# A graph network on one core: the gating graph in blocks of 32 chunks, twenty tiles of experts beside it, and the second biases on VectorE

## The chip, the core and the metric

The kernel is one program on one core of a Trainium2 chip. Its engines are called by their names in the profile: PE (TensorE, matmuls, with PEld for its weight loads), DVE (VectorE), ACT (ScalarE), POOL (GpSimd) and SP (SyncE, which issues most DMAs). The metric is the device time of the whole program in microseconds (us). Lower is better.

## The reference, cut to what matters

Four layers are applied one after the other to `x`, 3125 rows of 256 numbers in float32 (25 tiles of 128 rows, the last one partly filled), each added to `x`:

```
x = x + two graph attention convolutions(layernorm(x))        # 50000 edges, 8 heads, then 1
x = x + top-two expert network(layernorm(x))                  # gates from a graph attention of their own
x = x + relation attention(layernorm(x))                      # 50000 edges
x = x + eight-expert network(layernorm(x))
```

The change is in the second layer and, for one detail, in the fourth:

```
h = (x @ W_gat)                                # 16 numbers a row: 4 heads of 4
e = leaky_relu(a_src[src] + a_dst[dst])        # 32768 edges and the self loops, over the first 2048 rows
alpha = softmax of e over the edges of one dst
agg = sum of h[src] * alpha                    # then a layernorm, a mean over heads: 4 scores a row
top two of 4 scores -> softmax -> gate g
for e in 4 experts:  out += g_e * (gelu(x @ W1[e] + b1[e]) @ W2[e] + b2[e])     # 256 -> 512 -> 256
```

The expert outputs don't depend on the gates: only their weighted sum does. In the fourth layer each of 8 experts has two hidden layers of 256 and an output layer with bias `bo[e]`; all eight are weighed and summed.

## The kernel before, in words

**The gating attention** (names with `t_`, `fused_attention`) works on edges that were sorted by destination earlier, beside the second convolution. 128 edges are a chunk, four chunks a quad, and `g.block` chunks a block; for this graph (`g2`) a block has 16 chunks. The 32768 edges and one partly filled chunk for each of 16 tiles make 272 chunks: 17 blocks of 4 quads. POOL gathers one chunk's rows at a time by an indirect DMA (L2447); `rows` holds two blocks. SP loads the destination lanes of a quad (L2459), two quads ahead at most. For every quad DVE marks one-hot rows (`mark`, L2316) and PE expands the destination scores with them (`expand`, L2523). When a block is spread and gathered, its softmax chain runs (`softmax` on DVE, `turn_scores` on PE): scores added (L2352), leaky relu (L2356), a transpose on PE (L2548), scans on DVE (L2342), small transposes for what crosses a row (L2553, L2557), a correction (L2380), a transpose (L2562), a subtraction (L2385), Exp on ACT (L2498), a last transpose (L2567), and a copy of the weights on ACT (L2500). Only then are the block's rows weighed on DVE (L2328), summed by matmul with a one-hot (`sum_quad`, L2541) and added into the accumulator of their tile (L2338). These sums are done quad by quad in the next round of the loop, beside the expansion of the next block; PE's sum of a quad waits until DVE has added the quad before.

**Experts beside it** (`ExpertsBeside`, names with `t_a_beside`): the outputs of 12 of the 25 tiles are computed in this stage, four tiles and one expert (an item) in four quads: PE makes the hidden layer in the first two quads (L855), ACT applies Gelu (L875), PE makes the output in the other two (L865), and DVE copies two tiles at a time to `f_y` (L881), after the fourth quad.

**After the attention** the sums of tiles that lie in several blocks are merged: `EXTRA = g.blocks - 1` is 16 extra slots, and five loops of DVE run over them one by one (L2688, L2692, L2701, L2707, L2719). Then come the layernorm and the top-two gates (L2918 to L2950).

**`experts`** is called for the second layer (`f_e`) and for the fourth (`l_e`). A block of its own adds the second biases first: the gates are transposed on PE (L2983), copied by ACT (L2994), multiplied with the biases on PE (L2987) and added to `xs` by DVE (L3000), tile by tile. Then PE runs the experts of the tiles that are left, in blocks of four tiles (L3053 hidden, L3065 output; 13 tiles in `f_e`, 25 in `l_e`), ACT applies the activation (L3086), and DVE adds output times gate to `xs` (L3103). In `f_e` DVE first weighs the 12 ready tiles in one loop (L3111).

## Time and profile before

| what | us |
|---|---|
| median of three timed runs | 4052.83 (4049.97 to 4054.46) |
| the profiled execution | 4052.09 |
| its span, from the first to the last instruction | 4050.1 |
| gating attention | 1570 to 2060 |
| merge of slots, layernorm, gates | 2060 to 2101 |
| biases of `f_e` | 2101 to 2129 |
| experts `f_e` | 2129 to 2312 |
| biases of `l_e` | 3488 to 3516 |
| experts `l_e` | 3516 to 4036 |

Times on the profile's axis count from the start of the span. A stage ends when its last engine does, so a stage's length is what counts, and a busy engine within it only where another one waits for it. The granted clock of PE has two levels, 1.00 (2.4 GHz) and 0.50 (1.2 GHz); a value between is a mean over a stretch.

### The profile page before, as it was taken

The page shows a single profiled execution, that of the slowest core. Times are in us where ns is not written, and L with a number is a line of the kernel's source. Part 1 is how long each engine was busy: PE and PEld are TensorE (multiplying, and loading weights), DVE is VectorE, ACT ScalarE, POOL GpSimd, SP SyncE. Part 2 cuts the span into 40 slices and gives each one's busy share as a digit, 9 for nine tenths or more (in the row PEclk, how much of TensorE's full clock was granted, in tenths as well). Part 3 has the DMA queues.
Part 4 walks back from the last instruction along what each step waited for, and adds up shares of the span by engine and source line. Part 5 has one row for each costly group of instructions (what it writes and reads, how often), then busy time and mean ns, then how long its engine had stood idle before and what let it go on. Part 6 is the DMA issues. An engine that isn't in the chain of part 4 may idle for free. (4 is left out here: it accounts for less than half of the span.)

```text
span 4050.1 us, 48966 instructions
## 1 busy us (share of the span) xinstructions
PE 2640.7 (65%) x11175; PEld 1676.4 (41%) x11176; DVE 2322.4 (57%) x6339; ACT 1140.4 (28%) x2912; POOL 1809.8 (45%) x1878
## 2 busy tenths in 40 slices
PE   0345656336656527777549876887846863899998
PEld 0233434134334315455426642333324542555655
DVE  5467878747766573333443157888877998311111
ACT  0233434125545513444312100000003430222233
POOL 1177777337777733545600006777736962000000
PEclk9877877667877866777559985555558996699999
DMA  1555555135546513111200018999946750200000
GB/s 43 120 132 132 132 131 129 15 101 131 132 114 134 121 33 73 25 22 24 31 1 1 16 65 277 347 348 342 350 153 190 219 163 18 52 1 0 0 0 32
DMA packets 353207, 440.57 MB, mean 109 GB/s; under 512 B 96404, under 2 KB 294358, under 8 KB 353038
## 3 DMA queue, kind: packets, MB, share of 16 engines
q0 software_dynamic: 82688, 223.62, 20.5%
q1 hardware_dynamic: 247054, 194.57, 16.4%
q10 hardware_dynamic: 23296, 20.46, 1.7%
q8 instruction: 66, 1.08, 0.1%
q14 instruction: 103, 0.84, 0.1%
HBM read 363.82 MB, written 74.66 MB: 108 GB/s over the span
## 5 line engine op out<-in xcount | busy, mean ns | idle before, releaser
L2447 POOL DMA_INDIRECT c_a_rows<-table,g_src_col x832 | 807.7, 971 | 430.5 <-issue 237.3
L1044 POOL DMA_INDIRECT r_a_rows<-table,r_a_slot x416 | 395.6, 951 | 556.6 <-DVE r_a_slot L956 426.5
L2541 PE MATMUL c_a_psA<-c_a_rows,c_a_onehot 128*128 128x273 f32 (+1 forms) x1664 | 517.9, 449 | 89.7 <-ACT c_a_rows L2480 64.1
L1073 PE MATMUL r_a_psE<-r_query_parts,r_a_onehotT 128*128 x1248 | 342.1, 413 | 143.2 <-DVE r_store L1000 97.3
L2338 DVE TENSOR_TENSOR c_agg<-c_agg,c_a_psA 128x273 f32 (+1 forms) x832 | 355.3, 427 | 103.0 <-PE c_a_psA L2541 69.7
L2541 PEld LDWEIGHTS c_a_psA<-c_a_rows,c_a_onehot 128*128 128x128 f32 x1664 | 322.7, 214 | 209.0 <-ACT c_a_rows L2480 113.2
L2447 POOL DMA_INDIRECT t_a_rows<-table,g_src_col x272 | 257.8, 948 | 257.6 <-PE t_a_psA L2541 120.6
L2470 ACT ACTIVATE c_a_onehot<-iota,g_lane_col 128x128 f32<-128x128 f32 x832 | 265.7, 390 | 295.3 <-PE c_a_psA L2541 281.2
L3103 DVE SCALAR_TENSOR_TENSOR xs<-l_e_psY,l_gate,xs 128x256 f32 (+1 forms) x200 | 83.6, 477 | 436.7 <-PE l_e_psY L3065 436.7
L1370 POOL TENSOR_TENSOR r_c_rows<-r_c_rows,r_store 128x256 f32<-128x256 f32 x312 | 232.3, 773 | 108.8 <-DMA r_c_rows<-spill 107.5
L3086 ACT ACTIVATE l_e_hidden<-l_e_psH,l_bias,l_scale 128x512 f32<-128x512 f32 (+1 forms) x224 | 162.7, 731 | 377.4 <-PE l_e_psH L3053 377.0
L1436 PE MATMUL r_c_psA<-r_c_rows,r_c_onehot 128*128 128x261 f32 x832 | 213.2, 399 | 64.5 <-DVE r_c_onehot L1447 28.2
L1073 PEld LDWEIGHTS r_a_psE<-r_query_parts,r_a_onehotT 128*128 128x128 bf16 x1248 | 121.4, 120 | 212.4 <-issue 159.3
L1436 PEld LDWEIGHTS r_c_psA<-r_c_rows,r_c_onehot 128*128 128x128 f32 x832 | 151.7, 192 | 125.8 <-DVE r_agg L1460 76.8
L3053 PE MATMUL l_e_psH<-l_xT,l_w 128*128 (+2 forms) x448 | 182.5, 553 | 0.9 <-PEq L2978 0.8
L3053 PE MATMUL l_e_psH<-l_e_hidden,l_w 128*128 128x512 f32 (+1 forms) x448 | 181.1, 547 | 0.0
L3065 PE MATMUL l_e_psY<-l_wo,l_e_hidden 128*128 128x256 f32 x800 | 180.7, 379 | 0.0
L2328 DVE TENSOR_TENSOR c_a_rows<-c_a_rows 128x256 f32<-128x256 f32 x416 | 170.2, 420 | 3.4 <-ACT c_a_rows L2500 3.4
L1312 ACT ACTIVATE r_b_val<-r_b_ps 104x512 f32<-104x512 f32 x4 | 2.4, 597 | 601.1 <-PE r_b_ps L1272 601.1
L2523 PE MATMUL c_a_psE<-c_node_parts,c_a_onehotT 128*128 x832 | 96.9, 186 | 113.2 <-DVE c_a_onehotT L2316 110.7
L1460 DVE TENSOR_TENSOR r_agg<-r_agg,r_c_psA 128x261 f32 x416 | 159.7, 422 | 16.9 <-PE r_c_psA L1436 13.9
L3065 PEld LDWEIGHTS l_e_psY<-l_wo,l_e_hidden 128*128 128x128 f32 x800 | 151.5, 190 | 38.2 <-issue 10.3
(614 smaller groups left out, 4632.5 us busy)
## 6 DMA issues: line engine op xcount, KB each, us to landing
spill<-r_a_rows SPq DMA_DIRECT2D x104, 512.0 KB
r_c_rows<-spill SPq DMA_DIRECT2D x104, 512.0 KB, 4.9
c_a_lanes<-g_lane_rows SPq DMA_DIRECT2D x208, 128.0 KB, 3.3
c_a_rows<-table,g_src_col POOLq DMA_INDIRECT x832
r_a_lanes<-g_lane_rows ACTq DMA_DIRECT2D x104, 128.0 KB
t_a_lanes<-g_lane_rows SPq DMA_DIRECT2D x68, 128.0 KB, 3.0
r_a_kinds<-g_type_rows ACTq DMA_DIRECT2D x104, 64.0 KB
r_a_rows<-table,r_a_slot POOLq DMA_INDIRECT x416
```

The lines of the kernel that those rows point to most:

```text
L1044: nc.gpsimd.indirect_dma_start(out=rows[:, b, k, :], out_offset=None, in_=table[:, :], in_offset=bass.IndirectOffsetOnAxis(ap=slot[:, b, k ...
L1073: last = nc.tensor.matmul(psE[:, h, n, i * NV:(i + 1) * NV], onehotT[:, h, k, :], nodes_flat[:, bass.ds(tiles[k] * (PARTS * NV) + part * N ...
L1370: last = nc.gpsimd.tensor_tensor(per_head, per_head, store_flat[:, bass.ds((q * K + k) * W, heads)].unsqueeze(2) .broadcast_to([P, heads, ...
L1436: nc.tensor.matmul(ps[:, (K * b + k) % BANKS, 0:AW], onehot[:, b, k, :], weighted, start=True, stop=True).then_inc(summed, 1)
L2328: nc.vector.tensor_tensor(per_head, per_head, mine[:, width:width + H].unsqueeze(2) .broadcast_to([P, H, width // H]), ALU.mult).then_inc( ...
L2338: nc.vector.tensor_tensor(place, place, psA[:, n % BANKS, 0:RW], ALU.add).then_inc(added, 1)
L2447: nc.gpsimd.indirect_dma_start(out=rows[:, q % RQ, k, 0:width + H], out_offset=None, in_=table[:, :], in_offset=bass.IndirectOffsetOnAxis( ...
L2470: nc.scalar.activation(onehot[:, q % RING, k, :], c.iota[:, :], ACT.Abs, bias=g.lane[:, chunk:chunk + 1], scale=-1.0).then_inc(measured, 1)
L2541: nc.tensor.matmul(psA[:, n % BANKS, 0:RW], onehot[:, q % RING, k, :], rows[:, q % RQ, k, :], start=True, stop=True).then_inc(summed, 1)
L3053: last = nc.tensor.matmul(psA[:, banks[layer] + m, 0:tiles * P], weights[:, e, k, m * P:(m + 1) * P], src, start=(k == 0), stop=(k == inpu ...
L3065: last = nc.tensor.matmul(psB[:, e % 2, t // 2, (t % 2) * D:(t % 2 + 1) * D], bufs[-1][:, e % 2, k, t * P:(t + 1) * P], last_w[:, e, k, :] ...
L3086: nc.scalar.activation(bufs[layer][:, e % 2, m, 0:tiles * P], psA[:, banks[layer] + m, 0:tiles * P], func, bias=bias[:, e, m:m + 1], scale ...
```

## The change

The gating graph gets blocks of 32 chunks (`Graph("g2", ..., 32)`). The number of chunks is now rounded up to a block: 288 chunks, 72 quads, 9 blocks of 8 quads, and 8 extra slots.

An item of four tiles and one expert is cut into 8 pieces: parts 0 to 3 make a quarter of the hidden layer each, parts 4 to 7 the output of one tile each. 20 tiles make 160 pieces, 18 a block: 13 go to the block's 8 quads (one or two each) and 5 to the spots of the softmax chain: two ahead of the first transpose, one behind it, one behind the transposes of the carries, one behind the transpose of the maxima. The last 8 of the 20 tiles don't fit beside the rest in SBUF: DVE writes them two at a time to `leaving`, SP stores that to DRAM (16 stores), and the next write waits for the store before it. They are loaded back in two DMAs when `experts` begins. DVE adds the second bias where it copied before (`b2` is now loaded spread over the partitions).

In `experts` the bias block is gone. DVE adds bias times gate for a block's tiles before it waits for the item's matmuls; this holds for `l_e` too. The ready tiles are weighed one expert at a time inside the first block. `f_e` has 5 tiles left: one whole block and one tile. In the second convolution, the sort for this graph makes its own row of chunk numbers by an `iota` on POOL, ahead of the first gather.

```diff
-        self.chunks = -(-(edges // P + tiles) // (RING * QUAD)) * (RING * QUAD)
+        self.chunks = -(-(edges // P + tiles) // block) * block
...
+    PIECES = 8
...
+    def tensor(self, pe, p):
+        item, blk, e, part = self.place(p)
+        if part < 4:
+            wait_after(pe, self.shaped, 4 * item + part - 1)
+            for k in range(KD):
+                last = self.nc.tensor.matmul(self.psH[:, part % 2, :], self.w1[:, e, k, part * P:(part + 1) * P],
+                                             self.xT[:, k, blk * (4 * P):(blk + 1) * (4 * P)], start=(k == 0),
+                                             stop=(k == KD - 1))
+            last.then_inc(self.made, 1)
         else:
-            half = share - 2
+            t = part - 4
             pe.wait_ge(self.shaped, 4 * item + 4)
...
+    def vector(self, v, p):
+        item, blk, e, part = self.place(p)
+        if part in (5, 7):
+            half, left = part // 7, self.leaves(p)
+            v.wait_ge(self.finished, 4 * item + part - 3)
+            if left is None:
+                out = self.y[:, blk * 4 + 2 * half:blk * 4 + 2 * half + 2, e, :]
+            else:
+                out = self.leaving[:, :, :]
+                wait_after(v, self.sent, 16 * left[0])
+            self.nc.vector.tensor_tensor(out, self.psY[:, half, :].rearrange("p (t d) -> p t d", t=2),
+                                         self.b2[:, e, :].unsqueeze(1).broadcast_to([P, 2, D]),
+                                         ALU.add).then_inc(self.yielded, 1)
+
+    def sync(self, sp, p):
+        item, blk, e, part = self.place(p)
+        left = self.leaves(p)
+        if left is not None:
+            n, first = left
+            sp.wait_ge(self.yielded, 2 * item + part // 7 + 1)
+            sp.dma_start(self.y_late[first:first + 2, :, e, :].rearrange("t p d -> p t d"),
+                         self.leaving[:, :, :]).then_inc(self.sent, 16)
...
+        GAPS = 5
+        per_block = -(-beside.pieces // NB) if beside is not None else 0
+
+        def pieces(k, spot):
+
+            if beside is None or not 0 <= k < NB:
+                return range(0)
+            in_quads = max(per_block - GAPS, 0)
+            a, b = ((n * in_quads // BQ if n <= BQ else in_quads + n - BQ) for n in (spot, spot + 1))
+            return range(min(k * per_block + a, beside.pieces), min(k * per_block + b, beside.pieces))
...
@@ on VectorE, the loop over quads @@
+                        for p in pieces(k, i - 1) if i else ():
+                            beside.vector(v, p)
                     for n in range(K if k else 0):
                         add(k * BQ - 1, n)
+                    for p in pieces(k, BQ - 1):
+                        beside.vector(v, p)
                     if k < NB:
                         softmax(k)
+                    for spot in range(BQ, BQ + GAPS):
+                        for p in pieces(k, spot):
+                            beside.vector(v, p)
...
@@ on SyncE, behind the load of a quad's lanes @@
+                    k, i = divmod(q - 1, BQ)
+                    for spot in (*range(BQ - 1, BQ + GAPS),) if i == 0 else (i - 1,):
+                        for p in pieces(k - (i == 0), spot):
+                            beside.sync(sp, p)
...
@@ on ScalarE @@
+                    beside_spot(k, BQ)
+                    beside_spot(k, BQ + 1)
                     act.wait_ge(scored, k + 1)
...
+                    beside_spot(k, BQ + 2)
                     act.wait_ge(shifted, k + 1)
                     nc.scalar.activation(weight[:, :, :], weight[:, :, :], ACT.Exp).then_inc(exped, 1)
+                    beside_spot(k, BQ + 3)
...
@@ experts, on VectorE @@
+                        for t in range(tiles):
+                            rows, share = rows_of(t)
+                            last = nc.vector.scalar_tensor_tensor(rows, last_b[:, e, :], share, rows, ALU.mult, ALU.add)
+                        last.then_inc(biased, 1)
+                        v.wait_ge(biased, item + 1)
                         v.wait_ge(finished, item + 1)
...
-        g2 = Graph("g2", w["L0_ffn_edge_index"].shape[1], 2048 // P, P, 32, 16)
+        g2 = Graph("g2", w["L0_ffn_edge_index"].shape[1], 2048 // P, P, 32, 32)
```

On PE, at the end of a block of the gating attention, before (`t_a_psA` is the sum of the block before, `beside_psY` the experts, the rest the softmax chain):

```order
L2541 MATMUL t_a_psA<-t_a_rows,t_a_onehot 128x25 x4
L865 MATMUL t_a_beside_psY<-f_w,t_a_beside_hidden 128x256 x8
L2548 MATMUL t_a_psZ<-ident,t_a_z 64x128
L2553 MATMUL t_a_psZ<-ident,t_a_ends 2x64
L2557 MATMUL t_a_psZ<-ident,t_a_state 64x2 x2
L2562 MATMUL t_a_psE<-ident,t_a_most 128x64
L2567 MATMUL t_a_psW<-ident,t_a_weight 128x64
```

And now, at the end of the second block:

```order
L2556 MATMUL t_a_psA<-t_a_rows,t_a_onehot 128x25 x4
L862 MATMUL t_a_beside_psY<-f_w,t_a_beside_hidden 128x256 x12
L852 MATMUL t_a_beside_psH<-f_xT,f_w 128x512 x2
L2569 MATMUL t_a_psZ<-ident,t_a_z 128x128
L852 MATMUL t_a_beside_psH<-f_xT,f_w 128x512 x2
L2575 MATMUL t_a_psZ<-ident,t_a_ends 2x128
L2579 MATMUL t_a_psZ<-ident,t_a_state 128x2 x2
L852 MATMUL t_a_beside_psH<-f_xT,f_w 128x512 x2
L2585 MATMUL t_a_psE<-ident,t_a_most 128x128
L852 MATMUL t_a_beside_psH<-f_xT,f_w 128x512 x2
L2591 MATMUL t_a_psW<-ident,t_a_weight 128x128
```

A piece of the hidden layer is two matmuls of 512 columns, a piece of the output four of 256. Three pieces stand between the transposes of the chain and two more ahead of it, behind the two of the last quad.

On SP, the queue of the gating attention in the blocks whose tiles leave, now; before, it held only the lane loads (68 of them in a row):

```order
L2461 DMA t_a_lanes<-g_lane_rows 128x512 x50
L894 DMA f_y_late<-t_a_beside_leaving 128x2x256 x2
L2461 DMA t_a_lanes<-g_lane_rows 128x512 x2
L894 DMA f_y_late<-t_a_beside_leaving 128x2x256
L2461 DMA t_a_lanes<-g_lane_rows 128x512
L894 DMA f_y_late<-t_a_beside_leaving 128x2x256
```

Each store waits on SP for DVE, and the lane loads behind it wait with it.

On DVE, from the gates on, at the start of the experts `f_e`, before:

```order
L2950 TENSOR_TENSOR f_gate<-t_picks 128x100
L2908 UNCONDITIONAL_BRANCH
L2996 UNCONDITIONAL_BRANCH
L3000 TENSOR_TENSOR xs<-xs,f_e_psY 128x256 x25
L2978 UNCONDITIONAL_BRANCH
L3093 UNCONDITIONAL_BRANCH
L3111 SCALAR_TENSOR_TENSOR xs<-f_y,f_gate,xs 128x256 x48
L3103 SCALAR_TENSOR_TENSOR xs<-f_e_psY,f_gate,xs 128x256 x16
```

And now (the last four rows come four times, once for each expert):

```order
L2973 TENSOR_TENSOR f_gate<-t_picks 128x100
L2931 UNCONDITIONAL_BRANCH
L3094 UNCONDITIONAL_BRANCH
L3103 SCALAR_TENSOR_TENSOR xs<-f_y,f_gate,xs 128x256 x12
L3103 SCALAR_TENSOR_TENSOR xs<-f_e_late,f_gate,xs 128x256 x8
L3120 SCALAR_TENSOR_TENSOR xs<-f_b,f_gate,xs 128x256 x4
L3126 SCALAR_TENSOR_TENSOR xs<-f_e_psY,f_gate,xs 128x256 x4
```

The 25 additions from the bias matmuls are gone, and 24 rows of weighing and bias stand ahead of the four additions of an item.

## Rows read from the trace of the kernel before

**Rows 1.** Stretches: us, busy of PE, PEld, DVE, ACT, POOL, clock, DMA share, GB/s.

```profile
1570.00:1935.00 365.00, 276.25 (x1191) 184.45 (x1191) 122.06 (x595) 162.52 (x346) 197.08 (x208) 0.79 0.16 25
1935.00:2060.00 125.00, 62.83 (x303) 53.48 (x303) 49.78 (x281) 42.56 (x117) 60.75 (x64) 0.50 0.16 23
3515.60:4036.00 520.40, 519.28 (x1696) 313.04 (x1696) 83.60 (x200) 162.70 (x224) 0.00 (x0) 1.00 0.00 0
```

**Rows 2.** Timeline of PE, a block with experts: start, length, what, [idle before].

```profile
1631.60 5.95 PE L855 MATMUL t_a_beside_psH<-f_xT,f_w 128*128 128x512 f32 x8
1637.39 0.25 PE L2523 MATMUL t_a_psE<-t_node_parts,t_a_onehotT 128*128 x4
1638.38 3.68 PE L855 MATMUL t_a_beside_psH<-f_xT,f_w 128*128 128x512 f32 x8
1641.90 0.25 PE L2523 MATMUL t_a_psE<-t_node_parts,t_a_onehotT 128*128 x4
1654.27 0.42 PE L2548 MATMUL t_a_psZ<-ident,t_a_z 128*64 128x128 f32 x1 [3.14 <-DVE t_a_z L2356]
```

**Rows 3.** Single microseconds around that block's chain, columns as in rows 1.

```profile
1626.00:1627.00 1.00, 0.26 (x2) 0.18 (x2) 0.52 (x4) 0.00 (x0) 0.81 (x1) 0.50 0.89 163
1636.00:1637.00 1.00, 1.00 (x4) 0.51 (x3) 0.00 (x0) 0.09 (x1) 0.73 (x1) 0.91 0.20 10
```

**Rows 4.** Timeline of the last block's chain and sums, no experts beside it.

```profile
2039.66 0.23 DVE L2356 SCALAR_TENSOR_TENSOR t_a_z<-t_a_z 128x64 f32<-128x64 f32 x1 [0.15 <-DVE t_a_z L2352]
2041.82 0.45 DVE L2342 TENSOR_TENSOR_SCAN t_a_state<-t_links,t_a_psZ 2x64 f32<-2x64 f32 x2 [0.35 <-PE t_a_psZ L2553]
2045.67 1.87 PE L2541 MATMUL t_a_psA<-t_a_rows,t_a_onehot 128*128 128x25 f32 x8 [0.73 <-DVE t_a_rows L2328]
2049.20 1.87 PE L2541 MATMUL t_a_psA<-t_a_rows,t_a_onehot 128*128 128x25 f32 x8 [1.66 <-DVE t_a_rows L2328]
2059.81 0.18 DVE L2338 TENSOR_TENSOR t_agg<-t_agg,t_a_psA 128x25 f32 x1 [0.21 <-DVE t_agg L2338]
```

**Rows 5.** Timeline: first and sixteenth gather, and the first block's scores.

```profile
1571.10 0.97 POOL L2447 DMA_INDIRECT t_a_rows<-table,g_src_col  x1 [61.94 <-POOLq L2634]
1589.90 0.94 POOL L2447 DMA_INDIRECT t_a_rows<-table,g_src_col  x1 [0.30 <-issue]
1592.42 0.27 DVE L2352 TENSOR_TENSOR t_a_z<-t_a_rows,t_a_psE 128x64 f32<-128x64 f32 x1
```

**Rows 6.** DMAs of that stage: count, KB each, median us to landing.

```profile
t_a_lanes<-g_lane_rows SPq DMA_DIRECT2D x2, 128.0 KB, 3.1
```

**Rows 7.** Timeline, the merge: four of its five loops over sixteen slots.

```profile
2062.45 4.74 DVE L2688 TENSOR_TENSOR t_top<-t_top,t_share 128x4 f32 x16
2070.22 4.45 DVE L2701 TENSOR_TENSOR t_recip<-t_recip,t_agg 128x4 f32 x16
2076.12 1.25 DVE L2707 TENSOR_TENSOR t_share<-t_share,t_recip 128x4 f32<-128x4 f32 x16
2079.66 4.96 DVE L2719 TENSOR_TENSOR t_agg<-t_agg 128x16 f32 x16
```

**Rows 8.** Timeline: start of both bias blocks, first expert matmuls of `l_e`.

```profile
2101.42 5.49 PE L2983 MATMUL f_e_psH<-ident,f_gate 128*4 128x128 f32 x25 [42.94 <-PEq L2908]
3488.44 5.27 PE L2983 MATMUL l_e_psH<-ident,l_gate 128*8 128x128 f32 x25 [7.43 <-PEq L3174]
3515.88 4.60 PE L3053 MATMUL l_e_psH<-l_xT,l_w 128*128 128x512 f32 x5 [0.78 <-PEq L2978]
```

**Rows 9.** Timeline of DVE in `f_e`, and one interval of `l_e`.

```profile
2128.96 19.46 DVE L3111 SCALAR_TENSOR_TENSOR xs<-f_y,f_gate,xs 128x256 f32<-128x256 f32 x48 [0.32 <-PEq L2978]
2152.72 1.66 DVE L3103 SCALAR_TENSOR_TENSOR xs<-f_e_psY,f_gate,xs 128x256 f32<-128x256 f32 x4 [4.29 <-PE f_e_psY L3065]
2207.99 1.66 DVE L3103 SCALAR_TENSOR_TENSOR xs<-f_e_psY,f_gate,xs 128x256 f32 x4 [19.23 <-PE f_e_psY L3065]
3993.18 1.66 DVE L3103 SCALAR_TENSOR_TENSOR xs<-l_e_psY,l_gate,xs 128x256 f32 x4 [8.66 <-PE l_e_psY L3065]
```

More of the change, by code:

```diff
@@ new lines, in place, with leaves @@
+    def place(self, p):
+        item, part = divmod(p, self.PIECES)
+        return (item, *divmod(item, self.experts), part)
+    def leaves(self, p):
+        item, blk, e, part = self.place(p)
+        first = blk * 4 + part - 5
+        return (2 * item + part // 7 - self.early * self.experts // 2, first - self.early) if (
+            part in (5, 7) and first >= self.early) else None
+    def tensor(self, pe, p):
[7 more added lines that the diff above has]
+            last.then_inc(self.made, 1)
@@ L859, in tensor @@
         else:
-            half = share - 2
+            t = part - 4
             pe.wait_ge(self.shaped, 4 * item + 4)
-            wait_after(pe, self.yielded, 2 * item + half - 1)
-            for t in range(2):
-                for k in range(4):
-                    last = self.nc.tensor.matmul(self.psY[:, half, t * D:(t + 1) * D],
-                                                 self.hidden[:, k, (2 * half + t) * P:(2 * half + t + 1) * P],
-                                                 self.w2[:, e, k, :], start=(k == 0), stop=(k == 3))
@@ L868, in tensor @@
[L868 to L882 removed]
+            if t % 2 == 0:
+                wait_after(pe, self.yielded, 2 * item + t // 2 - 1)
@@ new lines, in tensor, with scalar @@
+            for k in range(4):
+                last = self.nc.tensor.matmul(self.psY[:, t // 2, t % 2 * D:(t % 2 + 1) * D],
+                                             self.hidden[:, k, t * P:(t + 1) * P], self.w2[:, e, k, :],
+                                             start=(k == 0), stop=(k == 3))
+            last.then_inc(self.finished, 1)
+    def scalar(self, act, p):
+        item, blk, e, part = self.place(p)
+        if part < 4:
+            act.wait_ge(self.made, 4 * item + part + 1)
+            self.nc.scalar.activation(self.hidden[:, part, :], self.psH[:, part % 2, :], ACT.Gelu,
+                                      bias=self.b1[:, e, part:part + 1]).then_inc(self.shaped, 1)
@@ new lines, in vector @@
+    def vector(self, v, p):
+        item, blk, e, part = self.place(p)
+        if part in (5, 7):
[9 more added lines that the diff above has]
+                                         ALU.add).then_inc(self.yielded, 1)
@@ new lines, in sync, with all_sent @@
+    def sync(self, sp, p):
+        item, blk, e, part = self.place(p)
+        left = self.leaves(p)
[4 more added lines that the diff above has]
+                         self.leaving[:, :, :]).then_inc(self.sent, 16)
+    def all_sent(self, sp):
+        sp.wait_ge(self.sent, 16 * (self.y_late.shape[0] // 2 * self.experts))
@@ L3094, in _, with weigh_ready @@
             def _(v):
+                step = Steps(nc, v, weighed)
+                def weigh_ready(e):
+                    for t in range(ready_tiles):
+                        if t >= early_tiles and (t - early_tiles) % B == 0 and e == 0:
+                            v.wait_ge(back[(t - early_tiles) // B], 16)
+                        mine = ready_y[:, t, e, :] if t < early_tiles else late[:, t - early_tiles, e, :]
+                        step.mark(nc.vector.scalar_tensor_tensor(xs[:, t, :], mine, gate[:, t, e:e + 1], xs[:, t, :],
+                                                                 ALU.mult, ALU.add))
+                    wait_after(v, weighed, step.n)
                 def body(blk, tiles):
@@ L3117, in feed_forward_top_two, with _ @@
+            if late_tiles:
+                @block.sync
+                def _(sp):
+                    for n in range(late_tiles // B):
+                        sp.dma_start(late[:, n * B:(n + 1) * B, :, :],
+                                     late_y[n * B:(n + 1) * B, :, :, :].rearrange("t p e d -> p t e d")
+                                     ).then_inc(back[n], 16)
 def feed_forward_top_two(nc, c, g2, w, xs, scratch):
```

213 lines of the change are left out of this document (73 added, 140 removed).

## Prediction

> **What bounds the kernel now.** I read the stages first (rows 1), then the order of work in the gating attention (rows 2 to 5), then the two expert stages (rows 8, 9). The program is a row of stages, so what the change is worth is the sum of what each touched stage gives up.
>
> In the gating attention no engine is full: PE is busy for 276 of 365 us with experts beside it and for 63 of 125 us without, at a clock of 0.79 and 0.50 [rows 1]. What sets its pace is a round: a quad's sum on PE, DVE's additions, the next sum; and, once a block, a softmax chain in which PE, DVE and ACT wait for each other. The reader is to see in [rows 2] that a quad with its share of experts takes 1641.90 - 1637.39 = 4.51 us, and that PE sits idle for 3.14 us ahead of the chain; in [rows 4] that a block without experts spends 2045.67 - 2039.66 = 6.0 us from its scores to its first sum. In [rows 3] the clock is 0.50 at 1626, in the chain, and back only within 1636, when PE has been dense since 1631.60 [rows 2] and before. In both expert stages PE is busy for nearly the whole time (519.28 of 520.40 us in the last [rows 1]), so there only PE's work counts; the bias blocks ahead of them are 27 us each in which PE, ACT and DVE hand over single tiles [rows 8, 9].
>
> **The change, part by part.**
>
> *Bias blocks.* The experts' first matmul can start where the first gate transpose started. `f_e`: 2128.96 - 2101.42 = 27.5 us (DVE and PE enter the experts together, so DVE's first row gives the end). `l_e`: 3515.88 - 3488.44 = 27.4 us [rows 8, 9]. Both: -54.9. In their place DVE gets an operation for each tile and expert, of the form that weighs the ready tiles: 19.46 / 48 = 0.405 us [rows 9]. In `l_e` that is 4 x 0.405 = 1.6 us an item, where DVE waited 8.66 us for PE before each [rows 9]: hidden. If that cover were gone it would be 200 x 0.405 = 81 us. At the very end the last two additions get a bias between them, at most 0.5 us. The load of `bo` grows, but lies far ahead of its use: 0.
>
> *Experts `f_e`.* Two whole blocks of four tiles are gone. One block is 2207.99 - 2152.72 = 55.3 us [rows 9]: -110.5. DVE has now 4 x (20 x 0.405 + 1.6 + 1.7) = 45.6 us in the first block. The first item's matmuls are done 2152.72 - 2128.96 = 23.8 us after the start [rows 9]. By then DVE needs 8.1 + 1.6 = 9.7 us and the returned tiles. PE waits for DVE's first item only one item later, after a quarter of a block or 13.8 us more, so the two loads of 2.1 MB may take 23.8 + 13.8 - 9.7 = 28 us. The nearest row is a lane load, 0.13 MB landed in 3.1 us [rows 6], which would make 50 us for each if large ones went no faster, and cost 70; but most of those 3.1 us don't grow with the size, so I take them as hidden. At the fourth item PE's last output follows the third after half an interval, while DVE still needs 8.1 + 1.6: DVE ends about 6 us after PE. The next wait of PE for it comes two items later, as long, in the block of one tile. I cost it at 0, with 5 as the likely upper end.
>
> *Merge.* Sixteen extra slots become eight. The five loops take 4.74, 4.45, 1.25 twice (the one not shown is like the one at 2076.12) and 4.96 us [rows 7]: 16.6 us in all, half of it is -8.3. PE waits through all of this.
>
> *Gating attention.* Four terms, from 1570.4 to 2060.0 before.
>
> Start: the chain of a block waits for all its gathers. They come every (1589.90 - 1571.10) / 15 = 1.253 us, and the scores start 2.5 us behind the last [rows 5]. With 32 chunks: 1571.1 + 31 x 1.253 + 2.5 = 1612.4, scores ready at 1613.9, 21 us later than before.
>
> A round of 8 quads, at the full clock. A piece is 3.41 / 2 = 1.71 us (eight matmuls from 1638.38 to 1641.90, less the last one's overlap [rows 2]). Five quads have two pieces: 5 x 4.51 = 22.6. Three have one: PE alone would take 2.80, but sum, additions, marks and next sum take 3.53 at the half clock without marks [rows 4], of which 0.8 is the slower sum; with a mark of 0.3 I take 3.0 each, 9.0. Where the output piece directly follows the last hidden piece, it waits for ACT's Gelu, 0.9 us about once a block: 1.0. The chain: five pieces, 8.5; its own matmuls, 1.6; DVE's scans and the correction mostly behind pieces, except where no piece stands, between the transpose of the ends and that of the carries (0.45 + 0.35 [rows 4], and twice the length now: 1.2) and from the last transpose to the weighed rows (0.9); 0.5 for hand-overs. That is 12.7, and the round 45.3 us. A bound from below is the gathers' pace, 32 x 1.253 = 40.1. Eight rounds: 362. The first chain begins at the half clock, because PE has waited for the gathers: three pieces and a sum slower, +4.
>
> Tail: from the last scores 2059.99 - 2039.66 = 20.3 us [rows 4], four quads more at 3.53 (2049.20 - 2045.67), and 2 for the pieces in it: 36.5.
>
> Leaving tiles: the buffer is single. Twice (in the eighth and the ninth block) two leave within one chain, and DVE waits for the first store before it weighs: a DMA here lands in 3.1 us [rows 6], 2 x 3. In some of the other eleven or so cases SP is late with the lanes: 2. Together 8; from 0 to 16 x 3.3 = 53.
>
> Sum: 1613.9 + 4 + 362 + 36.5 + 8 = 2024.4 against 2060.0: -35.6, with eight tiles more done.
>
> The `iota` in the second convolution holds up its first gather by under 0.5 us: +0.5. The bias within DVE's copy changes nothing: a copy is hidden behind PE's sum.
>
> Total: -54.9 - 110.5 - 8.3 - 35.6 + 0.5 = -208.8. The profiled execution took 4052.09: 3843.3; it lies 0.7 below the median of the timed runs, so 3844.
>
> The sum rests most on PE's clock staying up through the chain. In [rows 3] it fell with PE idle before the chain (3.14 us [rows 2]) and holding only five short transposes in it; the new chain holds about 10 us of work in 12.7. The Trainium skill ("TensorE: Matmul & The Clock Gate", Part 4: PE-mode transpose) says that a transpose does not count as PE being busy in the way a matmul does. By that rule the transposes keep nothing up, but three pieces among them still do; it raises the chance of the first rival and changes no term.
>
> A switch of activation tables stands twice in a chain now. The Trainium skill ("ScalarE: Activation LUTs", What ACT_TABLE_LOAD costs) puts a switch at 1.28 us and 1.38 us of draining. By that page each switch on the path would add 1.4 us, an estimate of up to 25 us over nine blocks; I leave it out of the sum, since the Exp has two pieces' time of slack.
>
> **Rivals.**
>
> *The clock falls in each chain.* For it: it does so before, in every block [rows 1, 3]. Against: PE was idle then. The price: three pieces at 2.9 instead of 1.71 (5.95 / 2 for a pair [rows 2]), 3.5 us; and after it a pair at 5.95 for 3.68, a sum and an expansion slower by 1.1: 3.4. Eight times 6.9 = 55: 3899.
>
> *The pieces lengthen the chain by themselves.* The waits between the transposes are short, and if a piece always lands just ahead of the transpose that DVE waits for, nothing overlaps: chain 6.0 + 2 for the wider tiles, and 8.5 of pieces = 16.5 instead of 12.7, eight times 3.8 = +30: 3874. Against it: DVE's scans (0.45 each) and Exp do run behind a piece.
>
> *The stores hold the queue.* Each of the 16 stands ahead of a lane load on SP, and a lane load takes 3.1 us to land with only two quads of lanes held [rows 6]. All on the path: 53 instead of 8, 3889.
>
> *Slower than before.* In `l_e` PE's output of an item waits for the additions two items back. If the bias operations and their waits took DVE more than the interval (1.66 + 8.66 = 10.3 us an item [rows 9]), the stage would follow DVE. DVE has 48 full items with 8.66 us of cover each, 416 us, and 200 such operations: the 208 us are lost again where 200 operations take 416 + 208 us, from 3.1 us each on, eight times the 0.405 of the row. At 3.3 us the time is 4090.
>
> *The change doesn't do what it says*: if the marks or gathers, not PE, set the round, as at the pace of 40.1 plus the chain of 12.7, a round is 52.8, +60: 3904. But two blocks of rows are held, so gathers run on through the chain.
>
> **How the numbers follow.** The forecast, 61 in 100, with its own range of 3826 to 3862. The clock 14, the lengthened chain 12, the stores 7, the gathers 4, slower 1, and 1 for no change. Range: from 3826 (a round of 43.5 and free stores) to 3888, which takes in the lengthened chain and the half of the clock's and the stores' cases. About 0.2 % (8 us) is what a measurement can tell from no change: faster 0.98, within 0.01, slower 0.01.
>
> **What would show it.** Right: the first expert matmuls 0.5 us behind the gates in both stages; `f_e` about 72 us long; its last additions within 1 us of PE's last output; five merge loops of eight; the scores of the first block at 1612, and then nine blocks 45 us apart at a clock near 1.00 from the second on. Wrong: blocks over 50 us apart, a clock under 0.9 between 1650 and 1970, PE idle in `l_e`, DVE waiting for a DMA ahead of its weighing in more than two blocks.

## The result, and the profile after

| | before | after |
|---|---|---|
| median of the timed runs | 4053.4 us (4 runs, 4050.0 to 4054.5) | 3826.4 us (4 runs, 3815.6 to 3830.2) |
| profiled execution | 4052.1 us, span 4050.1 | 3825.1 us, span 3823.3 |
| mean granted clock | 0.762 | 0.784 |

After over before is 0.9437 [0.9417, 0.9457]: 5.6 % faster. The changed kernel was run again on another chip: 0.9457 [0.9443, 0.9471]. The forecast was 3844; the measured median is 17.6 us lower, at the low end of the range (3826).

Where the 226.8 us of span went, by boundaries in the two profiles (the moments are the means and variances, on DVE, that open a stage):

| stretch | before | after | difference | predicted |
|---|---|---|---|---|
| start to the first gather of the gating attention | 1571.1 | 1566.8 | -4.3 | +0.5 |
| first gather to the last addition | 488.9 | 444.4 | -44.5 | -35.6 |
| merge, gates, bias block, to the experts | 69.0 | 32.6 | -36.3 | -35.8 |
| experts `f_e`, to the moments of the relation stage | 201.7 | 91.2 | -110.5 | -110.5 |
| relation stage, to the moments of the last stage | 1113.9 | 1113.7 | -0.2 | 0 |
| last stage to the end | 605.6 | 574.5 | -31.1 | -27.4 |

The profile of the changed kernel, stretch by stretch (us, then busy time of PE, PEld, DVE, ACT, POOL, then clock, DMA share, GB/s), the answer to [rows 1] and [rows 3]:

```profile
1521.00:1566.00 45.00, 31.82 (x150) 31.30 (x150) 16.28 (x79) 14.19 (x65) 0.00 (x0) 0.50 0.57 137
1658.00:1703.00 45.00, 43.25 (x214) 29.10 (x212) 19.52 (x95) 25.84 (x58) 34.04 (x36) 1.00 0.22 36
1931.00:1943.50 12.50, 10.49 (x28) 6.38 (x29) 3.44 (x23) 3.76 (x7) 0.00 (x0) 0.51 0.21 54
1973.00:2012.00 39.00, 18.46 (x81) 16.57 (x79) 13.11 (x76) 8.23 (x22) 0.00 (x0) 0.60 0.04 14
3256.80:3260.80 4.00, 4.00 (x36) 4.00 (x35) 2.03 (x9) 2.10 (x4) 0.00 (x0) 0.92 1.11 349
3289.90:3811.60 521.70, 519.58 (x1696) 313.11 (x1696) 167.67 (x400) 162.77 (x224) 0.00 (x0) 1.00 0.00 0
```

A block of the gating attention now holds PE at 43 of 45 us and a clock of 1.00, its chain included. The last row is `l_e`: DVE does twice the work and PE is as full as before.

The start of the gating attention, and the third block's chain with the quads behind it (timeline; start, length, engine, line, operation, [idle before <- what ended it]), against [rows 2, 4, 5]:

```profile
1566.84 0.97 POOL L2449 DMA_INDIRECT t_a_rows<-table,g_src_col  x1 [61.72 <-POOLq L2657]
1609.25 0.29 DVE L2356 SCALAR_TENSOR_TENSOR t_a_z<-t_a_z 128x128 f32<-128x128 f32 x1 [0.16 <-DVE t_a_z L2352]
1700.73 0.27 PE L2569 MATMUL t_a_psZ<-ident,t_a_z 128*128 128x128 f32 x1
1700.84 1.88 PE L852 MATMUL t_a_beside_psH<-f_xT,f_w 128*128 128x512 f32 x4
1703.70 0.28 PE L2579 MATMUL t_a_psZ<-ident,t_a_state 2*128 2x2 f32 x2 [0.87 <-DVEq L2373]
1708.80 1.04 PE L2556 MATMUL t_a_psA<-t_a_rows,t_a_onehot 128*128 128x25 f32 x8 [0.86 <-DVE t_a_rows L2328]
1709.69 1.97 PE L862 MATMUL t_a_beside_psY<-f_w,t_a_beside_hidden 128*128 128x256 f32 x8
1711.50 0.25 PE L2538 MATMUL t_a_psE<-t_node_parts,t_a_onehotT 128*128 x4
1735.30 1.05 PE L2556 MATMUL t_a_psA<-t_a_rows,t_a_onehot 128*128 128x25 f32 x8
1743.05 1.99 PE L862 MATMUL t_a_beside_psY<-f_w,t_a_beside_hidden 128*128 128x256 f32 x8 [1.46 <-ACT t_a_beside_hidden L871]
1744.88 0.27 PE L2569 MATMUL t_a_psZ<-ident,t_a_z 128*128 128x128 f32 x1
```

In the whole round, the third, PE waits 0.87 us for DVE ahead of the transpose of the carries, 0.86 for the weighed rows and 1.46 for a Gelu. A round is counted here from the first transpose of one block's chain to that of the next. The first transposes of the nine blocks lie 48.9, 42.3, 44.2, 43.5, 44.4, 42.4, 44.4 and 53.9 us apart. The long eighth round looks so (same view):

```profile
1925.31 0.69 DVE L884 TENSOR_TENSOR t_a_beside_leaving<-t_a_beside_psY,f_b 128x512 f32<-128x512 f32 x1 [0.22 <-DVE t_a_rows L2393]
1926.03 7.04 SPq L894 DMA_DIRECT2D f_y_late<-t_a_beside_leaving  x2
1931.98 0.69 DVE L884 TENSOR_TENSOR t_a_beside_leaving<-t_a_beside_psY,f_b 128x512 f32<-128x512 f32 x1 [5.98 <-DMA f_y_late<-t_a_beside_leaving]
1933.01 1.88 PE L2556 MATMUL t_a_psA<-t_a_rows,t_a_onehot 128*128 128x25 f32 x8 [6.32 <-DVE t_a_rows L2328]
2011.08 0.18 DVE L2338 TENSOR_TENSOR t_agg<-t_agg,t_a_psA 128x25 f32 x1 [0.21 <-DVE t_agg L2338]
```

Two pairs leave within one chain. DVE waits 5.98 us for the first to be stored, PE stands for 6.32 us, and the clock is 0.51 from 1931.0 to 1943.5 us (the third row of the stretches).

Merge, experts and last stage, against [rows 7 to 9]:

```profile
2013.18 2.30 DVE L2711 TENSOR_TENSOR t_top<-t_top,t_share 128x4 f32 x8
2024.67 2.41 DVE L2742 TENSOR_TENSOR t_agg<-t_agg 128x16 f32 x8
2043.89 4.84 DVE L3103 SCALAR_TENSOR_TENSOR xs<-f_y,f_gate,xs 128x256 f32<-128x256 f32 x12 [0.52 <-PEq L2931]
2051.64 1.67 DVE L3103 SCALAR_TENSOR_TENSOR xs<-f_e_late,f_gate,xs 128x256 f32<-128x256 f32 x4 [2.92 <-DMA f_e_late<-f_y_late]
2056.73 1.67 DVE L3103 SCALAR_TENSOR_TENSOR xs<-f_e_late,f_gate,xs 128x256 f32<-128x256 f32 x4 [3.41 <-DMA f_e_late<-f_y_late]
2115.98 0.48 DVE L3126 SCALAR_TENSOR_TENSOR xs<-f_e_psY,f_gate,xs 128x256 f32<-128x256 f32 x1 [0.72 <-PE f_e_psY L3066]
3289.93 9.62 PE L3054 MATMUL l_e_psH<-l_xT,l_w 128*128 128x512 f32 x16 [7.76 <-PEq L3200]
```

The loops are eight long, the experts start 0.5 us behind the gates, the returned tiles are there 7.8 and 12.9 us after their loads start, and `f_e` is 72.6 us long.

Something else happens ahead of the long round. POOL issues the gathers 1.25 us apart through the whole stage, but the packets of the last ones take much longer. The gathers' queue in a stretch of 40 us in the third round, and in one of 20 us in the eighth (queue, kind: packets, MB, share of the 16 DMA engines):

```profile
q0 software_dynamic: 1028, 0.33, 12.0%
q0 software_dynamic: 491, 0.16, 81.3%
```

That is 75 ns a packet against 530. It begins between the 266th and the 278th of the 288 gathers in every kernel here with leaving tiles. At most 272 chunks can hold edges; the last 16 come from rounding up to whole blocks of 32. The store that DVE waits for at 1926 us falls into this stretch.

### The profile page after: what moved, and what is told of

Same layout as the page of the kernel before. It is cut to its first block and busy times, and to the rows that moved or that the text cites. A ratio compares the mean times of both kernels' runs of the same rounds, so it can differ in the third digit from the quotient of the medians.

```text
span 3823.3 us, 48476 instructions
## 1 busy us (share of the span) xinstructions
PE 2525.3 (66%) x11025; PEld 1608.1 (42%) x11026; DVE 2382.4 (62%) x6409; ACT 1119.0 (29%) x2852; POOL 1826.4 (48%) x1895
## 5 line engine op out<-in xcount | busy, mean ns | idle before, releaser
L2449 POOL DMA_INDIRECT t_a_rows<-table,g_src_col x288 | 272.7, 947 | 149.2 <-issue 84.1
L1451 DVE TENSOR_TENSOR r_agg<-r_agg,r_c_psA 128x261 f32 x416 | 156.8, 420 | 12.7 <-PE r_c_psA L1427 10.3
```

The costliest lines, as they stand in the source:

```text
L2449: nc.gpsimd.indirect_dma_start(out=rows[:, q % RQ, k, 0:width + H], out_offset=None, in_=table[:, :], in_offset=bass.IndirectOffsetOnAxis( ...
```

## The experiments

Chips shift a run by some us, so each run is compared with runs on its own chip. The kernel before took 4040.1 us beside the first three variants and that with 12 tiles, 4036.2 beside that with 16 tiles, the changed kernel again, the one without Gelu stall and the blocks of 16, and 4040.5 beside the last two. The changed kernel itself ran on the second of these chips only.

**Two buffers for leaving tiles.**

```
-        self.leaving = s.enter_context(nc.sbuf_tensor(f"{name}_leaving", [P, 2, D], F32))
+        self.leaving = s.enter_context(nc.sbuf_tensor(f"{name}_leaving", [P, 2, 2, D], F32))
-                wait_after(v, self.sent, 16 * left[0])
+                wait_after(v, self.sent[left[0] % 2], 16 * (left[0] // 2))
```

> The changed kernel with two buffers for leaving tiles instead of one, so that VectorE waits for the store before the last and not for the last; to make room for it, the experts' attention keeps its scores and its maxima in one buffer and its weights in that of the forward scan (they never live at the same time). Theory (the single buffer is what makes the eighth round 53.9 us long against 43.5 for the six before it: VectorE waits 5.98 us for the first store, PE idles 6.3 us and runs at the half clock for the 12 us behind it): the eighth round comes to 44 +/- 1 us at a clock of 1.00, the tail loses the 2.2 us wait in the last chain, the kernel is 10 to 13 us faster than the changed one: 3814 to 3816 where that takes 3826. Rival (the stores themselves, on the queue of the lane loads or beside the gathers, are what holds the round): the eighth round stays over 50 us and the time within 3 us of 3826.

Measured: 3804.3 us (3798.8 to 3805.6), 0.9414 [0.9392, 0.9436]. By its ratio, 0.9437 or 0.9457, the changed kernel takes 3813 or 3821 on this chip, so the gain is 8 to 16 us, with intervals of some 10 either way; what it consists of is read from the profiles. The eighth chain, and its round and the one ahead of it:

```profile
1916.10 0.69 DVE L884 TENSOR_TENSOR t_a_beside_leaving<-t_a_beside_psY,f_b 128x512 f32<-128x512 f32 x1 [0.22 <-DVE t_a_rows L2398]
1917.32 0.69 DVE L884 TENSOR_TENSOR t_a_beside_leaving<-t_a_beside_psY,f_b 128x512 f32<-128x512 f32 x1 [0.52 <-PE t_a_beside_psY L862]
1917.92 0.17 DVE L2333 TENSOR_TENSOR t_a_rows<-t_a_rows 128x16 f32<-128x16 f32 x1
```

```profile
1866.00:1910.00 44.00, 40.80 (x210) 28.75 (x209) 17.75 (x90) 26.09 (x57) 33.27 (x35) 1.00 0.48 57
1910.00:1954.00 44.00, 41.49 (x218) 30.06 (x218) 16.95 (x88) 23.18 (x53) 8.52 (x9) 1.00 0.41 45
```

The second pair follows the first by 1.2 us, the clock stays at 1.00, and the eighth round is 43.5 us: the single buffer cost 10.4 us there. The rival (the stores or their queue hold the round by themselves) falls: the same stores are still made on the same queue. They are still slow there, though. The first store of this chain took 5.4 us to land, those made from 1860 to 1895 us 2.5 (median); in this kernel's second profile the two took 4.4 us where the eight from 1820 to 1890 us took 2.2. So a second buffer removes the wait, not its source. The slow gather packets fit as that source, since with blocks of 16 (272 chunks, no such packets) DVE's waits for a store are 2.3 to 2.6 us; no run tries it by itself. But this profile was 21.7 us of span shorter than the changed kernel's, more than the theory has: 10.4 in the eighth round, 2.1 in the tail, 2.3 in the first round (its clock was back sooner), and 6.7 ahead of the gating attention, in the projections, where PE was granted the full clock (two stretches of this kernel; the same two of the changed one had 0.50):

```profile
1534.00:1540.00 6.00, 6.00 (x57) 6.00 (x57) 2.29 (x8) 4.48 (x24) 0.00 (x0) 1.00 0.64 172
1540.00:1546.00 6.00, 6.00 (x58) 6.00 (x56) 0.00 (x0) 4.57 (x24) 0.00 (x0) 1.00 0.51 119
```

**All pieces beside the quads, none in the chain.**

```
-        GAPS = 5
+        GAPS = 0
```

> The changed kernel with all 18 pieces of a block beside the eight quads and none in the spots of the softmax chain. Theory A (the pieces in the chain cover it and keep the clock up): a chain leaves PE waiting for some 10.6 us (3.1 for the scores, 7.5 from the first transpose to the first sum) where 2.9 us are uncovered now, +7.7 us a round, and the clock falls in it as it did before the change, +6.9 a round; eight rounds, +117: 3943, with a clock near 0.5 for 10 us of each round. Theory B (the clock holds, since PE is denser in the quads than before the change): +62, 3888. Rival (VectorE and the gathers set the round and the spots are worth nothing): under +15, below 3841.

Measured: 3873.5 us (3865.3 to 3880.2), 0.9580 [0.9554, 0.9607]. By its ratio the changed kernel is at 3821 or 3813 on this chip (0.9457 or 0.9437 of 4040.1), so +53 to +61. The two profiles differ by 55.1 us of span, of which 47.8 lie between the first gather and the last addition and 7.0 in the relation stage, which the edit doesn't touch. A chain of this kernel, on PE:

```profile
1767.84 0.33 PE L2569 MATMUL t_a_psZ<-ident,t_a_z 128*128 128x128 f32 x1 [2.18 <-DVE t_a_z L2356]
1774.39 1.87 PE L2556 MATMUL t_a_psA<-t_a_rows,t_a_onehot 128*128 128x25 f32 x8
1776.08 5.59 PE L852 MATMUL t_a_beside_psH<-f_xT,f_w 128*128 128x512 f32 x8
```

The spots in the chain are worth 8.3 us a round (51.8 against 43.5), not nothing and not 14.6. The chain has 2.2 + 6.6 = 8.7 us without a piece where it had 2.9 (1700.73 to 1708.80 less three pieces), 5.8 more and not 7.7. The clock does fall, in each of the nine chains (a pair of pieces takes 5.59 us behind this one), but that costs only the other 2.5, not 6.9. Over the eight rounds this is +50.7 and not 66, since the first round was long before too and in the eighth the pairs leave farther apart (49.4 us against 53.9). Theory A was right in kind and twice too large; that the clock holds (B) is wrong, though its total is nearest. The run takes away work and lets PE stand at once, so it doesn't say which of the two the clock follows.

**The second biases alone.**

```
-                    nc.tensor.matmul(psB[:, t % 2, 0, 0:D], gateT[:, t * P:(t + 1) * P], last_b[:, :], ...)
...
-                    nc.vector.tensor_tensor(xs[:, t, :], xs[:, t, :], psB[:, t % 2, 0, 0:D], ALU.add)
...
+                            last = nc.vector.scalar_tensor_tensor(rows, last_b[:, e, :], share, rows, ...)
```

> The kernel before with the second biases on VectorE alone: no gate transposes and bias matmuls ahead of either group of experts, a bias in the copy of the ready tiles, four more operations an item. For want of room in SBUF the bias rows of the first group are a slice of its weights, so that its values differ; nothing in time hangs on them. Theory: -55 us against the kernel before (27.5 and 27.4), 3998. Rival (the part of the gain that the prediction missed lies in these edits: the second experts then start earlier behind the projections, or the tails shorten): -60 to -70. The stages ahead of the gating attention are those of the kernel before, word for word: if their 4.1 us of difference between the two profiles is the change's, they are as long here as in the profile before (the second group of statistics at 1519.4 us); if it is scatter, not.

Measured: 3987.2 us (3984.5 to 3999.3), 0.9871 [0.9847, 0.9896], -53 us. By stretches of the profile: gating attention with `f_e` 776.8 us against 802.9 (-26.1), last stage 578.3 against 605.6 (-27.3), together -53.4. The bias terms were right, and no missing gain lies in them. In the last stage the changed kernel is 3.8 us below this one.

**12 tiles beside, and 16.**

```
-        self.tiles, self.early = y.shape[1] + y_late.shape[0], y.shape[1]
+        self.tiles, self.early = y.shape[1], y.shape[1]
```

and, on top of the two buffers,

```
-        y_late = nc.dram_tensor("f_y_late", (2 * 4, P, E, D), F32).ap()
+        y_late = nc.dram_tensor("f_y_late", (4, P, E, D), F32).ap()
```

> The changed kernel with 12 tiles beside the gating attention instead of 20: nothing leaves, 11 pieces a block of which five stand in the chain, and the two blocks of tiles are back in the experts. Theory (PE sets a round at 18 pieces, and with 11 the gathers do, at 32 x 1.253 = 40.1 us): the rounds come from 43.5 (and 53.9 once) to 40.1, -41 us over eight rounds, -2 in the tail, +110.5 in the experts: +67, 3893. Rival (a round is set by hand-overs between the engines, not by PE's pieces or the gathers): rounds stay at 43, +98, 3924. Rival from below (the gathers have slack and PE sets the round down to 18 - 7 x 1.71 = 31.5 us): -98 in eight rounds, +12, 3838.

> Two buffers for leaving tiles and 16 tiles beside the gating attention (four of them leaving): 15 pieces a block, and one block of four tiles back in the experts, +55.3 us. Theory (the gathers' pace of 40.1, with hand-overs 40.8 as with 12 tiles, ends what a lighter round can give): rounds of 41, -2.5 each, so +55 - 20 = +35 against the variant with 20 tiles and two buffers, 3839. Rival (PE alone sets the round at this load): 43.5 - 3 x 1.71 = 38.4 a round, -41, +14.

Measured: 3896.2 us (3889.4 to 3901.1) and 3833.5 us (3823.7 to 3836.3). From the first chain on, the rounds with 12 tiles are 40.8 us on average (36.9 to 46.1), those with 16 tiles 40.0 for the first seven. With 16 tiles the scores of all nine blocks wait for the gathers (DVE):

```profile
1767.39 0.39 DVE L2357 TENSOR_TENSOR t_a_most<-t_a_rows,t_a_psE 128x128 f32<-128x128 f32 x1 [3.33 <-DMA t_a_rows<-table,g_src_col]
```

So the gathers' pace, 32 x 1.253 = 40.1 us, is the floor, and at 18 pieces PE stands 3.4 us above it. With 12 tiles the span is 72.7 us longer than the changed kernel's, of which 69.0 lie between the gating stage's and the relation stage's moments (67 expected). The time came out as expected, but not for the reason given: with 12 tiles the scores wait for the gathers in the first block only, and from then on PE sets the rounds, at a lower clock, as it waits more often between fewer pieces. Most of this stage:

```profile
1620.00:1930.00 310.00, 270.69 (x1295) 193.73 (x1294) 127.34 (x689) 166.76 (x390) 233.25 (x247) 0.84 0.22 35
```

With 16 tiles the time is 27 us above that of 20 tiles with two buffers (and no Gelu stall, next but one) on its chip; 35 were expected, with rounds of 41.

**The changed kernel again.**

> The changed kernel once more, unchanged, beside its variants on one chip. By its ratio to the kernel before, 0.9437, and the 4040 that this took with the first four variants, 3813. Theory: the eighth round is long again (50 to 55 us against 42 to 45 for the six ahead of it), since it is the store's 6 us; the time ahead of the gating attention and the projections of the second group of experts may or may not show PE at the full clock for some microseconds, which shifts a run by 3 to 7 us whatever the kernel. Rival (the long round was an accident of one execution): all rounds from the second on within 42 to 45.

Measured: 3817.7 us (3816.7 to 3822.6), 0.9457 [0.9443, 0.9471]. Its rounds: 46.2, 42.4, 44.3, 43.5, 44.4, 42.3, 44.4 and 53.3, with DVE waiting 4.94 us for the store. The long round belongs to the kernel.

**Two buffers, and no Gelu stall inside a spot.**

```
+                return at - 1 if n < BQ and at % beside.PIECES == 5 and in_spot(n - 1) == 2 else at
```

> Two buffers for leaving tiles, and in the quads the last hidden piece of an item and its first output piece no longer in one spot, so that a sum and an expansion stand between them while ScalarE computes the Gelu. Theory: the first removes the 10 us of the eighth round and 2 of the tail (as in the variant with that alone: 12 to 13 less than the changed kernel); the second removes most of the ten stalls of PE of 0.78 us behind a last hidden piece, 4 us: together 16 less than the changed kernel on the same chip. Rival (the stalls are slack that VectorE fills): no more than the 12 of the buffers.

Measured: 3806.5 us (3799.2 to 3809.0), 0.9427 [0.9413, 0.9441]: 11.3 below the changed kernel beside it. From the second on, rounds of 42.3 to 44.3, one of them (the fifth) shorter by 1.9 than with the buffers alone. In the first eight rounds the edit took away four of the six waits of 0.78 us; the two of 1.46 us, in front of the chain, stayed. The expected 4 us did not show in the time, and the 2.5 that the profile has would be too little to show.

**Blocks of 16.**

```
-        g2 = Graph("g2", ..., 2048 // P, P, 32, 32)
+        g2 = Graph("g2", ..., 2048 // P, P, 32, 16)
```

> The changed kernel with the gating graph in blocks of 16 again (17 blocks of four quads, 272 chunks), ten pieces a block of which five stand in the chain; the first experts' second bias is a slice of their weights to save room, so values differ. Theory (a block pays for its chain, so half as many chains are worth their number times what PE waits in one): the start is 20 us earlier, sixteen rounds of 17.1 for ten pieces, 4.4 for four sums and expansions and 4 to 5 for the uncovered chain and its transposes, 26 us each, 416 against 364 and a tail of 24 against 38: about +18 in the attention and +8 in the merge, 3839 where the changed kernel takes 3813. Rival (the blocks of 32 bring nothing but the merge): +8. Rival (the clock falls in each of the 17 chains, as before the change): +18 + 8 + 16 x 5 = +106. The stages ahead of the gating attention: if they come back to 1527.7 us for the mean and variance ahead of it, it was the graph's geometry that moved them; if they stay at 1523.6 to 1524.4, the sort's own edit.

Measured: 3841.9 us (3834.6 to 3843.8), 0.9509 [0.9491, 0.9527]: 24.1 above the changed kernel on its chip, 26 expected. The rounds are 24.0 to 26.1 us, but for one of 32.2 in which a pair waits 2.62 us for a store. PE then stands for 2.50 us, and the clock falls:

```profile
1880.58 1.84 PE L2556 MATMUL t_a_psA<-t_a_rows,t_a_onehot 128*128 128x25 f32 x8 [2.50 <-DVE t_a_rows L2328]
1881.00:1889.00 8.00, 8.00 (x25) 5.22 (x26) 2.10 (x15) 2.90 (x6) 4.68 (x5) 0.50 0.32 71
```

A wait of 2.15 us at the same place, in the next round, left the clock at 1.00. And the graph's geometry moves what lies ahead of it: the moments (DVE; durations, first and last start) in the kernel before, the changed one and this one:

```profile
L1531 DVE BATCH_NORM_AGGREGATE t_h_moments<-t_h_stats x25: 148/149/182, 1527.7 to 1529.3; 128x2 f32<-128x6 f32 x25
```

```profile
L1522 DVE BATCH_NORM_AGGREGATE t_h_moments<-t_h_stats x25: 148/149/182, 1523.6 to 1525.3; 128x2 f32<-128x6 f32 x25
```

```profile
L1522 DVE BATCH_NORM_AGGREGATE t_h_moments<-t_h_stats x25: 149/150/182, 1527.7 to 1529.3; 128x2 f32<-128x6 f32 x25
```

All three profiles with 17 blocks of 16 have 1527.7 to 1527.9, the nine with nine blocks of 32 have 1522.9 to 1526.0.

**More pieces in the first block; two buffers again.**

```
+            mine = 24 if k == 0 else (beside.pieces - 24) // (NB - 1)
+            start = 0 if k == 0 else 24 + (k - 1) * mine
```

> Two buffers for leaving tiles, and the 160 pieces dealt out otherwise: 24 in the first block, in which PE waits some 8 us for the gathers (32 x 1.253 us) before the first chain, and 17 in each of the eight others instead of 18. Theory: six more pieces in the first block fill the 8 us and add 2, eight rounds lose a piece each, 8 x 1.71 = 13.7, and come to 41.8 us, still above the gathers' 40: 11 us less than with two buffers alone, 3793. Rival (at 42 us a round the gathers and their waits set the pace already, as the 40.0 with 15 pieces suggests): rounds of 42.5 to 43, 4 to 8 us less, 3799. Rival (the first block's chain comes later by all of the pieces): 24 x 1.71 + 8 x 1.1 = 50 us from the first expansion to the chain where 41 are needed, +9 - 14 = -5.

> Two buffers for leaving tiles, once more, beside the variant that deals out the pieces otherwise. Theory: rounds of 42.3 to 44.4 throughout. What is open: in both variants with two buffers and 20 tiles PE ran at the full clock in the projections ahead of the gating attention (from 1534 us on), and at the half clock in all the others. If that hangs on the kernel, it shows again, and 6.5 us of the gain belong to it; if by chance, not.

Measured: 3797.5 us (3794.4 to 3803.9), 0.9395 [0.9375, 0.9415], and 3810.4 us (3804.3 to 3814.0), 0.9422 [0.9401, 0.9443]. The first chain comes at 1615.2, 5.6 us later than the changed kernel's (2.5 of it because the gathers began later), and PE waits 0.78 us ahead of its last piece instead of 8 us ahead of its transpose; all rounds but the last are 40.8 to 42.7 us, the first 41.7 against 48.5, since the clock is 1.00 from the start. At 12.9 us less than with the buffers alone (11 expected) this is the fastest version, 6 % below the kernel before and some 20 us below the changed one. The rival in which the gathers set this pace falls: the scores wait for them in the first block only (4.39 us, then 0.09 once).

And the two-buffer kernel's second profile has the projections at the half clock and the first gather 6.2 us later than in its first:

```profile
1534.00:1540.00 6.00, 6.00 (x31) 6.00 (x30) 1.77 (x6) 2.59 (x14) 0.00 (x0) 0.50 0.93 195
1540.00:1546.00 6.00, 6.00 (x30) 6.00 (x31) 0.00 (x0) 2.45 (x12) 0.00 (x0) 0.50 0.42 95
```

The same program has both, so this does not hang on the kernel.

## Why the prediction was right or wrong

The forecast was 3844 us, the measured time 3826, 18 lower. The mechanism came as written; the main step that failed is the price of a round, 45.3 us where the runs show 43.5. The terms one by one:

*Bias blocks* (-54.9): right, -53.4 in the profile with that change alone. DVE's additions were covered, as expected.

*Experts `f_e`* (-110.5): right, -110.5. The cost of 0 to 5 us for the returned tiles was 0: DVE waited 2.9 and 3.4 us for them, and PE not at all for DVE.

*Merge* (-8.3): right; with the bias block and the gates -36.3 against -35.8.

*Start of the gating attention*: right. The scores were ready 42.7 us after the first gather, 42.8 predicted. *First chain at the half clock* (+4): the first round was 48.9 us, 5 above the mean of the next six (46.2 in the second profile, 3 above).

*A round* (45.3): 1.8 too long. The six undisturbed rounds lie between 42.3 and 44.4 us, mean 43.5. Taken apart in the third round, 44.16 us: the five quads with two pieces took 4.52 as predicted. The three with one took 2.80 (a sum at 1708.80, the next at 1711.60), not the 3.0 to which I rounded DVE's path, since PE's own work set them: 0.6 less. The chain is what is left, 44.16 less 5 x 4.52 and 3 x 2.80, or 13.2; without the Gelu's 1.46 it is 11.7 where I put 12.7: 1.0 less. Of the bare stretches in it I had 1.2 + 0.9 + 0.5 for hand-overs, and PE shows 0.87 + 0.86. The Gelu was 0.5 longer than the 1.0 I had. That makes 1.1 in this round; the mean is 0.7 lower still, since waits for a Gelu are 0 in two of the six rounds and 0.8 to 1.6 in the others. Over eight rounds it is -14, and with the first one's excess over its +4 about -13.

*Leaving tiles* (8, from 0 to 53): about 12 to 13, 10.4 in the eighth round and 2.2 in the last chain. The place was right, twice in one chain, but not the price. I took the 3.1 us of a lane load for both. DVE's wait in the last chain was 2.2 us, but that in the eighth 6.0, beside the slow gather packets at the end, and the idle that it caused dropped the clock, a second cost that had no term. The 2 us for late lanes did not show: no wait of PE over 0.6 us in the eight rounds is one for them. The rival in which the stores hold the queue is refuted by the two buffers.

*The table switches* that I left out of the sum cost nothing on the path. In the fourth block's chain the load before the Exp takes 1.28 us, and ACT then waits 5.29 us for DVE; the load behind it is followed by its Gelu within 0.02 us, and PE does not wait there. (The 1.4 us a switch that the prediction named is the draining alone; with the load it would have been 2.66.)

*Ahead of the gating attention* (+0.5): wrong in sign. Nine blocks instead of 17 gave -4.3 here, in three small steps before the last scores of the second convolution. That it follows the geometry is shown by the blocks of 16; through which of its loads or tables was not tried.

*The last stage* (-27.4): -31.1. 2.8 of the rest lie in the projections, where PE ran at 0.92 for 4 us in the changed kernel and at 0.50 throughout in the kernel before and with the bias change alone. That is chance of the clock: the same kernel's second profile has 571.0 us for the stage where the first has 574.5, and the eleven profiles with this edit 570.8 to 578.3 us.

So the steps that failed are sizes. Ahead of the gating attention it is -4.8. Within it it is -8.9: the rounds about -13, the tail -1, the leaving tiles +4.6. Merge and gates add -0.5, the last stage -3.7, and the relation stage -0.2. Together these are the 18 us between 3843.3 and the profiled 3825.1. No rival came. That the total missed by no more is in part luck, since the leaving tiles cost more than their term and hid a third of the rounds' error.

The low end of the range was added up wrongly as well. A round of 43.5 us and free stores, its own conditions, are 8 x 1.8 + 8 = 22.4 us off 3844, which is 3821.6 and not 3826. The rounds did come at 43.5.

The rule that a transpose does not count as PE being busy (the Trainium skill, "TensorE: Matmul & The Clock Gate", Part 4) changed nothing, as the clock stayed at 1.00 with pieces between the transposes. Without them it fell at each chain, but there PE also stood idle, so no run here tests the rule by itself. I left out of the range that a profiled execution of this kernel can by itself be some 7 us off, as the projections show: its first runs spread over 14.7 us where those of before spread over 4.5 (and over 25 on another chip).

## What to carry to other kernels

When an engine waits in a chain of small steps, cut the work that could run beside it into pieces shorter than a step and give the chain its own share: 8 us a round here, and the clock with it. Ask then what is the next floor (the gathers, 3.4 us below) before moving more over. Once PE is full, a piece costs 1.71 us beside and saves 55.3 / 32 = 1.73 us in the experts, so by this estimate more of them gain nothing (not tried). Deal pieces by where the waits are, not evenly. Do not use a single buffer that leaves by DMA twice within one short stretch. And when a count is rounded up, look at what the padding does: here the last gathers filled the DMA engines.

## What the runs showed of the hardware

- PE's clock in a stretch of the same instructions, with PE busy throughout, was 1.00 in one execution and 0.50 in another of the same two-buffer kernel (1534 to 1546 us), which moved the first gather by 6.2 us. Of the twelve profiles, two had the full clock there.
- One idle stretch of 6.3 us on PE, out of a clock of 1.00, was followed by a clock of 0.51 until 1943.5 us, and with it cost 10.4 us. Waits of 0.9 and 1.5 us left it at 1.00 in every round of the changed kernel. One of 2.50 us (blocks of 16) was followed by 9 us at 0.50, one of 2.15 us in the next round was not. With 12 tiles it fell in nearly every round, in the second behind waits of 0.9, 0.9 and 1.6 us within 9 us.
- A store of 256 KB took 2.2 us to land (median of eight) beside gathers at their usual pace, and 4.4 to 6.0 us beside the last gathers of the stage.
- The packets of the indirect gathers, about 320 bytes each, took 75 ns in the third round and 530 ns in the last 20 us of the gathers, where the issue from POOL was as regular as before (1.25 us each). With 12 tiles, where nothing is stored, they took 130 ns in the same 20 us. With 272 chunks instead of 288, stores and all, no stretch like it appears. So both the padding and the stores seem to be needed; what makes these packets slow was not tried.
